# Gated cross-attention with a routed feed-forward: the bias copy, the low parts and the last up products are put in another order

### What is the reference?

```python
# x (64, 64, 128); context (64, 64, 128); H = 128, E = 64 experts of width 64, a shared one of width 256
def xattn(query, key, value, mask):             # one head of 8, tiled 16 times ahead of Wout
    q, k, v = query @ Wq + bq, key @ Wk + bk, value @ Wv + bv
    s = einsum('bqd,bkd->bqk', q, k) / sqrt(128)
    s = (s - mean(s)) / (std(s, ddof=1) + 1e-8) + where(mask, -1e-32, 0)
    return tile(softmax(s) @ v, (1, 1, 16)) @ Wout + bout

def ffn(x):
    scores = sigmoid(x @ router_w.T)            # 64 experts in 8 groups
    sfc = scores + correction_bias
    # a group's score is the sum of its two largest; 4 groups stay, then the 8 largest of their experts
    # combine = 2.5 * scores of those 8, divided by their sum
    routed = sum over e of combine[:, e] * (relu(x @ up_w[e]) ** 2 @ down_w[e])
    return routed + relu(x @ shared_up_w) ** 2 @ shared_down_w

x = x + tanh(g_xattn) * xattn(layernorm(x), context, context, mask)
x = x + tanh(g_ffn) * ffn(layernorm(x))
```

### Which lines change?

- DVE: the copy of bias_c stood before the softmax scaling and now stands behind the copies of pT; the rw_lo difference moves from there to before the softmax sums.
- ACT: the second copy of the values goes behind the exps, up_high(1) behind the copies of pT, up_high(2) behind the squares, up_high(3) behind the load of the sigmoid's table.
- PE: the second x2h product goes behind the value products, and two fillers instead of three stand before the transposes.
- Low parts: GpSimd does pieces 0 and 1, then rstd2, piece 3, the DMA issues, piece 4 after step 12 and piece 5 after step 17 of the routing, and pieces 6 to 8 after the first gate. Piece 2 is done on DVE, before v2.
- Loop j = 5 has the up products of pairs 13 and 14, and j = 6 those of 15 and 16 (before: one in each of j = 5 to 8). The relus on ACT follow the same table.

```diff
@@ -106,14 +106,15 @@
 
 
 AHEAD = 8
-UP_AFTER = {k: AHEAD + k for k in range(NPAIR - AHEAD)}
+UP_AFTER = {0: (8,), 1: (9,), 2: (10,), 3: (11,), 4: (12,), 5: (13, 14), 6: (15, 16)}
 ROUTED_WEIGHTS = 6
 SHARED_WEIGHTS = 2
 SQ_EARLY = 5
 SQ_LEAD = 6
 WARM = 8
-BETWEEN = 3
-UP_LO_EARLY = 4
+BETWEEN = 2
+UP_LO_EARLY = 2
+MAX_STEPS = (12, 17)
 UP_HI_ACT = 6
 LO_LAG = 3
 NG_T = 5
@@ -385,17 +386,22 @@
             pool.wait_ge(s_pn, 2)
             for p in range(UP_LO_EARLY):
                 up_low(pool, p)
+
+            pool.wait_ge(s_v2, 1)
+            pool.tensor_tensor(rstd2[:], v2[:], neg_half[:], ALU.pow).then_inc(s_rstd2, 1)
+            up_low(pool, UP_LO_EARLY + 1)
             rest = slice(UP_PIECES[UP_HI_ACT].start, NU)
             pool.dma_start(up_hi[:, rest, :], up[:, rest, :]).then_inc(l_uphi, 16)
-
-            pool.wait_ge(s_v2, 1)
-            pool.tensor_tensor(rstd2[:], v2[:], neg_half[:], ALU.pow).then_inc(s_rstd2, 1)
-            up_low(pool, UP_LO_EARLY)
             for c, units in enumerate(DN_CHUNKS):
                 pool.dma_start(dn_hi[:, split(units), :], dn[:, units, :]).then_inc(l_dnhi[c], 16)
 
+            for k, steps_done in enumerate(MAX_STEPS):
+
+                pool.wait_ge(s_route, steps_done)
+                up_low(pool, UP_LO_EARLY + 2 + k)
+
             pool.wait_ge(s_g[0], PAIR)
-            for p in range(UP_LO_EARLY + 1, len(UP_PIECES)):
+            for p in range(UP_LO_EARLY + 2 + len(MAX_STEPS), len(UP_PIECES)):
                 up_low(pool, p)
 
             def high(j):
@@ -449,22 +455,24 @@
             act.activation(m2[:, 0:H], m2[:, H:2 * H], ACT.Identity, bias=m_mean[:]).then_inc(s_mc, 1)
             act.copy(rw_hi[:], par("rwT")).then_inc(s_rwhi, 1)
             up_high(0)
-            for i in range(2):
+
+            def values(i):
 
                 act.wait_ge(s_vwp, i + 1)
                 act.copy(vw[:, 2 * i:2 * i + 2, :], vw_ps[i]).then_inc(s_vw, 1)
 
+            values(0)
             for i in range(2):
                 two = slice(2 * i, 2 * i + 2)
                 act.wait_ge(s_z, 2 * (i + 1))
                 act.activation(p_e[:, two, :], z_s[:, two, :], ACT.Exp).then_inc(s_p, 1)
-            up_high(1)
+            values(1)
             act.wait_ge(s_zero, 4)
             for i in range(2):
                 act.wait_ge(s_pTp, i + 1)
                 act.copy(pT[0:SEQ, i, 0, :], pT_ps[i][0:SEQ]).then_inc(s_pT0, 1)
 
-            up_high(2)
+            up_high(1)
             act.wait_ge(s_bias, 1)
             for i in range(2):
                 act.wait_ge(s_x2c, i + 1)
@@ -473,8 +481,9 @@
                 act.wait_ge(s_xlo, i + 1)
                 act.activation(x_sq[:, HALF[i]], x2h_ps[i], ACT.Square, bias=bias_c[:]).then_inc(s_xsq, 1)
 
+            up_high(2)
+            act.preload_act_table_set("sigmoid_and_others")
             up_high(3)
-            act.preload_act_table_set("sigmoid_and_others")
             up_high(4)
             up_high(5)
 
@@ -507,8 +516,8 @@
                     square(done)
                     done += 1
             for k in range(NPAIR):
-                if k in UP_AFTER:
-                    relu(UP_AFTER[k])
+                for j in UP_AFTER.get(k, ()):
+                    relu(j)
                 while done < min(NPAIR, k + SQ_LEAD + 1):
                     square(done)
                     done += 1
@@ -561,8 +570,6 @@
             dve.wait_ge(s_tg, 1)
             dve.wait_ge(s_bop, 1)
             dve.tensor_scalar(bias_o[:], bo_ps, par("bout"), tg[:, 0:1], ALU.add, ALU.mult).then_inc(s_bo, 1)
-            dve.wait_ge(s_bcp, 1)
-            dve.tensor_copy(bias_c[:], bc_ps).then_inc(s_bias, 1)
             dve.wait_ge(s_sigma, 1)
             dve.tensor_scalar(sig_e[:], sigma[:], (SEQ / (SEQ - 1.0)) ** 0.5, SIGMA_EPS * float(H) ** 0.5, ALU.mult,
                               ALU.add).then_inc(s_sige, 1)
@@ -575,6 +582,8 @@
                 dve.scalar_tensor_tensor(out=z_s[:, t, :], in0=z_s[:, t, :], scalar=rz[:, t:t + 1],
                                          in1=mask_t[:, t, :], op0=ALU.mult, op1=ALU.add).then_inc(s_z, 1)
 
+            dve.wait_ge(s_rwhi, 1)
+            dve.tensor_tensor(rw_lo[:], par("rwT"), rw_hi[:].bitcast(F32), ALU.subtract).then_inc(s_rwlo, 1)
             for i in range(2):
                 two = slice(2 * i, 2 * i + 2)
                 dve.wait_ge(s_p, i + 1)
@@ -588,14 +597,15 @@
             for i in range(2):
                 dve.wait_ge(s_pTp, i + 1)
                 dve.tensor_copy(pT[SEQ:P, i, 1, :], pT_ps[i][SEQ:P]).then_inc(s_pT1, 1)
-            dve.wait_ge(s_rwhi, 1)
-            dve.tensor_tensor(rw_lo[:], par("rwT"), rw_hi[:].bitcast(F32), ALU.subtract).then_inc(s_rwlo, 1)
+            dve.wait_ge(s_bcp, 1)
+            dve.tensor_copy(bias_c[:], bc_ps).then_inc(s_bias, 1)
             dve.wait_ge(s_bias, 1)
             for i in range(2):
 
                 dve.wait_ge(s_xhi, i + 1)
                 dve.scalar_tensor_tensor(out=x_lo[:, HALF[i]], in0=x2h_ps[i], scalar=bias_c[:],
                                          in1=x_hi[:, HALF[i]].bitcast(F32), op0=ALU.add, op1=ALU.subtract).then_inc(s_xlo, 1)
+            up_low(dve, UP_LO_EARLY)
             dve.wait_ge(s_ss, 1)
             dve.tensor_scalar(v2[:], ss_ps, 1.0 / H, LN_EPS, ALU.mult, ALU.add).then_inc(s_v2, 1)
             dve.wait_ge(s_lgTp, 1)
@@ -791,8 +801,7 @@
             pe.wait_ge(s_b, 1)
             pe.matmul(m_ps, par("wvT"), par("wout"), start=True, stop=True).then_inc(s_mp, 1)
             pe.matmul(bo_ps, par("wout"), par("bv"), start=True, stop=True).then_inc(s_bop, 1)
-            for i in range(2):
-                pe.matmul(x2h_ps[i], cmat[:], xT[:, HALF[i]], start=True, stop=False)
+            pe.matmul(x2h_ps[0], cmat[:], xT[:, HALF[0]], start=True, stop=False)
 
 
             pe.wait_ge(s_mc, 1)
@@ -803,6 +812,7 @@
                     ins = pe.matmul(vw_ps[i][:, b, :], ctxT_v[:, i, b, :], m2[:], start=True, stop=True)
                 ins.then_inc(s_vwp, 1)
 
+            pe.matmul(x2h_ps[1], cmat[:], xT[:, HALF[1]], start=True, stop=False)
             pe.wait_ge(s_bo, 1)
             pe.matmul(bc_ps, cmat[:], bias_o[:], start=True, stop=True).then_inc(s_bcp, 1)
 
@@ -953,8 +963,8 @@
                 if j == ROUTED_WEIGHTS:
                     routed_weights()
             for j in range(NPAIR):
-                if j in UP_AFTER:
-                    up_product(UP_AFTER[j])
+                for i in UP_AFTER.get(j, ()):
+                    up_product(i)
                 down_product(j)
```

### What did one profiled run look like?

The page is one execution under the profiler, slowest core; times in us unless marked ns, Lnnn a source line. Parts: engine busy times, 40 slices in busy tenths (PEclk is TensorE's granted clock), DMA queues, the critical chain, the costliest instruction groups (busy, mean ns, idle before and its releaser), DMA issues.

```text
span 77.3 us, 1094 instructions; the slowest of 8 cores (74.6 to 77.3 us)
## 1 busy us (share of the span) xinstructions
PE 69.8 (90%) x336; PEld 49.7 (64%) x336; DVE 54.9 (71%) x139; ACT 46.4 (60%) x65; POOL 32.4 (42%) x47
## 2 busy tenths in 40 slices
PE   5999899728989999989999999999999999869970
PEld 2365788317758888578466475577887887538740
DVE  2237470697273989999769779966977979999360
ACT  0606381558993999997999948649559693000000
POOL 5102541019999900009999999900221122200000
PEclk9999999999999999999999999999999999999999
DMA  1869989999817469800000725398527628560004
GB/s 19 242 144 285 227 225 286 288 326 314 310 52 183 156 114 328 303 0 0 0 0 4 271 72 208 133 375 307 189 87 269 233 91 322 199 239 0 8 0 136
DMA packets 4614, 13.43 MB, mean 174 GB/s; under 512 B 768, under 2 KB 1280, under 8 KB 4608
## 3 DMA queue, kind: packets, MB, share of 16 engines
q0 software_dynamic: 2160, 7.87, 29.7%
q1 hardware_dynamic: 2016, 5.01, 21.7%
q10 hardware_dynamic: 432, 0.48, 2.3%
HBM read 7.33 MB, written 0.26 MB: 98 GB/s over the span
## 4 chain that ended last, share of the span: by engine, by line
PE 47%; DVE 19%; issue 11%; POOL 9%; DMA 5%; ACT 4%; ACTq 1%; DVEq 0%; POOLq 0%
PE banks L879 11%; POOL up_lo L324 6%; PE banks L847 6%; PE banks L853 6%; PE banks L848 6%; DMA pa_s<-in_pa 5%; PE banks L891 4%; DVE g_lo L629 4%; PE banks L888 3%; PE banks L887 3%; PE banks L870 2%; DVE own L622 2%; POOL rstd L392 1%; PE banks L758 1%; ACT own L490 1%
## 5 line engine op out<-in xcount | busy, mean ns | idle before, releaser
L324 POOL TENSOR_TENSOR up_lo<-up_raw,up_hi 128x512 fp32r<-128x512 f32 (+1 forms) x9 | 10.8, 1222 | 13.2 <-DVE own L620 7.9
L847 PE MATMUL banks<-x_hi,up_hi 128*128 128x512 f32 x34 | 15.6, 459 | 0.0
L622 DVE TENSOR_TENSOR own<-own,banks 128x1024 f32<-128x1024 f32 x11 | 13.2, 1219 | 2.5 <-ACT own L494 2.4
L490 ACT ACTIVATE own<-banks 128x1024 f32<-128x1024 f32 x13 | 13.1, 1027 | 3.0 <-PE banks L853 3.0
L494 ACT ACTIVATE own<-own 128x1024 f32<-128x1024 f32 x13 | 13.3, 1057 | 0.0
L848 PE MATMUL banks<-x_hi,up_lo 128*128 128x512 f32 x34 | 13.3, 391 | 0.0
L853 PE MATMUL banks<-x_lo,up_hi 128*128 128x512 f32 x34 | 13.3, 395 | 0.0
L879 PE MATMUL banks<-own,dn_raw 128*128 128x512 f32 x20 | 9.4, 592 | 0.0
L629 DVE TENSOR_TENSOR g_lo<-own,g_hi 128x1024 fp32r<-128x1024 f32 x7 | 9.1, 1308 | 0.0
L888 PE MATMUL banks<-g_hi,dn_lo 128*128 128x512 f32 x22 | 8.7, 396 | 0.0
L887 PE MATMUL banks<-g_hi,dn_hi 128*128 128x512 f32 x22 | 8.7, 395 | 0.0
(11 more groups left out here) (151 smaller groups left out, 105.2 us busy)
## 6 DMA issues: line engine op xcount, KB each, us to landing
g_hi<-own POOLq DMA_DIRECT2D x7, 512.0 KB, 2.9
g_hi<-up_raw POOLq DMA_DIRECT2D x4, 512.0 KB, 2.9
up_raw<-in_up SPq DMA_DIRECT2D x2, 512.0 KB, 7.7
dn_raw<-in_dn SPq DMA_DIRECT2D x2, 512.0 KB, 11.9
dn_hi<-in_dn POOLq DMA_DIRECT2D x2, 512.0 KB, 5.9
up_raw<-in_up SPq DMA_DIRECT2D x1, 640.0 KB, 10.6
dn_raw<-in_dn SPq DMA_DIRECT2D x1, 640.0 KB, 12.0
up_hi<-in_up POOLq DMA_DIRECT2D x1, 640.0 KB, 4.5
```

The costliest lines, as they stand in the source:

```text
L324: eng.tensor_tensor(up_lo[:, UP_PIECES[p], :], up_raw[:, UP_PIECES[p], :], up_hi[:, UP_PIECES[p], :].bitcast(F32), ALU.subtract).then_inc( ...
L490: act.activation(act_t[j], h_ps[SLOT_OF[j]], ACT.Relu).then_inc(s_relu, 1)
L622: dve.tensor_tensor(act_t[j], act_t[j], weight.unsqueeze(1).to_broadcast([P, PAIR, NTOK]), ALU.mult).then_inc(s_g[j], PAIR)
L847: pe.matmul(h, up_hi[:, i, :], x_hi[:], start=True, stop=False)
```

### What were the times without the change?

| | |
|---|---|
| time, median of 3 (range) | 79.31 us (79.14 to 79.38) |
| the profiled execution's own time | 79.12 us |
| its span, slowest core (all cores) | 77.3 us (74.6 to 77.3) |
| PE busy | 69.8 us, 90% of the span |
| DVE busy | 54.9 us, 71% |
| ACT busy | 46.4 us, 60% |
| POOL busy | 32.4 us, 42% |
| PE busy from 24.0 to 33.0 us | 8.69 of 9.00 us |
| PE busy from 36.6 to 60.5 us | 23.90 of 23.90 us |
| PE busy from 60.5 to 70.0 us | 8.64 of 9.50 us |
| DVE busy from 60.5 to 70.0 us | 9.08 of 9.50 us |

### Faster or slower?

Change in run time: +1.2%.

| | before | after |
|---|---|---|
| time, median of 5 (range) | 79.38 us (79.14 to 79.59) | 80.74 us (79.93 to 84.14) |
| ratio of the times, 95% interval | | 1.0125 (1.0083 to 1.0166) |
| the profiled execution's own time | 79.12 us | 80.45 us |
| its span, slowest core (all cores) | 77.3 us (74.6 to 77.3) | 78.3 us (76.9 to 78.3) |
| first transpose of the routed weights, slowest core | 33.07 us | 32.37 us |

The kernel became 1.25% slower, about 1.0 us.

What follows compares the result with a forecast made beforehand. TensorE was taken as nearly gapless from the routed weights' transposes on, so gains there reach the end. From 79.31 us, 1.8 gained in front and 1.65 lost at the end gave 79.1 us, range 78.2 to 80.1.

Steps and rivals of the forecast that it cites:

- The end: Last pairs: relu 16 ahead of square 12 puts gate 12 2.79 us later and low 13 about 1.65 us later.
- The front: Attention and routing up to the routed weights' transposes: exp near 12.9, x_hi about 1.5 us earlier, 1.8 us gained there.
- The low parts beside the maxima: Routing: the two GpSimd low parts beside the maxima may stretch some steps; no separate size given.
- Low part 2 on VectorE, ahead of v2: Routing: low part waits for up_high 2 and holds v2; early gain stops at 1.2 us, time 79.8 us.

### Why was the prediction wrong?

The prediction was 79.1 us, within 78.2 to 80.1, with faster as the likeliest side. Measured were 1.0125 times the time before, about 80.4 us, and a median of 80.74 us. It was a sum of a gain of 1.8 us in front and a loss of 1.65 us at the end (79.31 less 1.8 plus 1.65 is 79.16). Measured on the slowest core were a gain of 0.70 us in front and a loss of 1.71 us at the end. The kernel is slower because the last up products and their relus in twos hold ScalarE's squares back, which costs those 1.71 us, and because the front gives back less than half of what was counted on.

**The end, the main cause of the slower time: as predicted.** The step said that ScalarE's order relu 15, relu 16, square 12 holds gate 12 until the product of pair 16 is done, and that VectorE, which has no slack after that, hands the delay on to TensorE: 1.65 us. In the profile the stretch from the routed weights to the last products grew from 39.86 to 41.57 us, 1.71 us, on all eight cores alike. Applied alone to the kernel before, the twos gave a ratio of 1.025 and the same stretch of 41.5 to 41.6 us. Counted from the routed weights, relu 16 started at 24.65 us, where relu 15 had started before (24.69), and gate 12 came 2.74 us later than before, against 2.79 forecast. With the whole change but the ups in ones the stretch was 39.8 to 39.9 us again and the ratio 0.990. And with the ups in twos, but one square after each relu, the stretch was 38.7 us and the ratio 0.974. So it is not the order of the products on TensorE that costs the time, it is the squares that stand in ScalarE's queue behind a relu whose product is not there yet.

**The front: the term of 1.8 us was mis-sized, and this is the step that failed.** At the slowest core the routed weights came 0.70 us earlier (33.07 to 32.37), and the change without the twos was worth 0.8 us of time (1.0% of 79.33). Its first steps already missed. The exps came at 13.45 us, not 12.9, because the first value copy ahead of them in ScalarE's queue waited 1.51 us for the value products (to 12.97). And x_hi moved by 0.52 us, not 1.5. The prediction took the durations of TensorE's products from one core of one profile and moved them as they were. They are not fixed:

| core | value products, us | granted clock, 14 to 18 us | x_hi | routed weights |
|---|---|---|---|---|
| before, 2 | 2.64 | 1.00 | 18.36 | 33.07 |
| before, 4 | 2.81 | 1.00 | 18.33 | 33.05 |
| before, 5 | 1.99 | 0.64 | 15.90 | 31.96 |
| after, 4 | 2.96 | 1.00 | 16.31 | 30.84 |
| after, 1 | 3.78 | 1.00 | 17.84 | 32.37 |
| after, 6 | 1.99 | 0.66 | 15.70 | 31.82 |

The same eight half products take 379 ns each at one rate and 634 ns at the other, and each core passes from the lower to the higher at a moment of its own. In one profile of a kernel with a filler product ahead of the values, a core whose granted clock read 0.50 at that point took the same 634 ns for a product of 256 columns, so the lower rate is the lower of the clock's two levels. Where the rise came early enough in them (core 4, 2.81 before and 2.96 us after) the gain was 2.2 us, more than predicted. Where all eight ran at the lower rate (core 1 after), it was eaten: before, they would have been hidden behind the softmax, for the transposes waited 1.5 us for VectorE; now the softmax is done and the transposes wait for TensorE. With the transposes put in front of the bias product and the second x2h product, a core with the same 3.78 us had x_hi at 16.75 instead of 17.59. And a third kind of core was at full rate from the start of the value products. The slowest of this kind gained almost nothing (31.96 to 31.82): its granted clock was 0.64 before and 0.66 after from 14 to 18 us, and in the two us ahead of that TensorE had been busy for only 0.51 and 1.06 us. What the fall costs shows in the changed kernel with the up products one by one again: three of its cores of this kind had a clock of 0.57 to 0.63 from 14 to 18 us and reached the routed weights at 31.51 to 31.84 us; the fourth kept 1.00 and was there at 29.80. The metric takes the slowest core, so the gain of one kind is cut off where the next kind begins. Even with no core at 3.78 us (the second x2h product put back in front of the values) the last core was at 31.8, a gain of 1.3 us. In no profile did the last core gain 1.8 us; the nearest was 1.7 us (31.4), with the transposes moved up. No run shows what decides which kind a core is, so part of the 0.70 us is the luck of the profiled execution.

Putting both corrected terms together: 0.70 us gained, 1.71 us lost, 1.01 us slower, as the spans have it (77.3 to 78.3 us).

**The low parts beside the maxima: right in kind.** They were said to stretch some steps. Every core shows one: the copy of the four largest group scores (128x16 elements) took 0.95 us on the slowest core after (0.95 to 0.97 on all eight), 0.17 us before. On the slowest core the last of TensorE's own up products started at 31.84 us, and at their usual pace of 0.23 us the transposes could have followed at 32.07; they started at 32.37, so there the copy cost at most 0.30 us. On core 0 TensorE waited 0.87 us for VectorE at that point.

**Low part 2 on VectorE, ahead of v2**, was named as the danger: on the slowest core it waited 1.12 us for up_high(2) and ran from 20.41, and v2 followed at 21.02, 0.44 us earlier than before. The sums of squares had begun at 19.86 and took 1.05 us, so v2 could have been computed at about 20.9: the low part held it by some 0.1 us.

### What carries over to other kernels?

When two products are issued together to feed an engine behind them earlier, look at what stands in that engine's queue: each relu waits for its product at the head, and older work that was ready, here squares 11 and 12, is held behind it. Change both orders together; here the same twos went from a loss of 1.7 us to a gain of 1.1 us. And on several cores, don't size a gain on the slowest core's trace alone: list the cores by kind, and ask which kind will be the slowest afterwards.

### What did the runs show of the hardware?

- TensorE's rate early in the kernel differs from core to core. The column of the granted clock says 1.00 for the slowest core after from 8 to 12 us, while its products of 256 columns take 634 ns each, and 379 ns later or on other cores. So that column does not show the rate at which a core starts; the durations do. It does show a later fall: where it read 0.50 from 8 to 11 us on one core (the kernel with a filler ahead of the values), such products took 634 ns as well. The 1.00 of the slowest core before is no different: from 8 to 12 us its products of 256 columns ahead of the values took 634 to 774 ns. The Trainium skill, "TensorE: Matmul & The Clock Gate", Part 1, section "What's actually happening", says that the unit which watches the activity runs free of the kernel's start, so that the moment of the rise varies; it has 1.2 GHz as the default and 2.4 GHz once busy. The trace agrees that the moment varies: the value products took 1.99, 2.96, 3.13, 3.32 and 3.78 us on cores of one execution. The same section of the Trainium skill gives plus or minus half a microsecond for it; here one core was at the higher rate at 9.1 us and another still at the lower one at 14.4 us, so between the cores the spread is wider, and the measurement decides.
- A pause can be answered late. On core 0 after, which was at full rate at the start of the value products, TensorE was busy for 0.46 of the 2.00 us from 12 to 14 us (its longest idle time there was 1.17 us), and the granted clock was 0.57 from 14 to 18 us, while it was busy for 3.89 of 4.00 us; within that it was 0.50, the lower of its two levels, from 14.50 to 17.50. The windows of that core show it: start and end, length, busy time of PE, PEld, DVE, ACT and POOL, then granted clock, share of the DMA engines and GB/s.

```profile
12.00:14.00 2.00, 0.46 (x2) 0.14 (x1) 1.83 (x10) 1.35 (x4) 0.00 (x0) 1.00 0.96 297
14.00:18.00 4.00, 3.89 (x16) 3.42 (x17) 1.71 (x5) 2.54 (x7) 2.53 (x2) 0.57 0.98 298
18.00:20.00 2.00, 2.00 (x14) 1.47 (x12) 1.25 (x3) 1.97 (x4) 0.45 (x1) 1.00 1.00 355
```

  The fall does not always come. In the eight profiles 32 cores ran all value products at the higher rate; 28 of them had a clock of 0.57 to 0.66 from 14 to 18 us, and four kept 1.00, each of them the first core of its execution at the routed weights. Core 3 of the kernel with the ups in ones is one of the four, with nearly the same work from 12 to 14 us as core 0 above:

```profile
12.00:14.00 2.00, 0.52 (x2) 0.14 (x1) 1.86 (x10) 1.31 (x4) 0.00 (x0) 1.00 1.01 295
14.00:18.00 4.00, 3.62 (x24) 2.83 (x24) 1.80 (x7) 3.29 (x9) 2.54 (x2) 1.00 0.94 320
```

  What decides it was not settled.

- A small copy on VectorE can wait for a whole pass of GpSimd. The timeline of the slowest core after, where the low part starts just ahead of the copy:

```profile
26.35 1.28 POOL L325 TENSOR_TENSOR up_lo<-up_raw,up_hi 128x512 fp32r<-128x512 f32 x1 [0.39 <-DVE gs L650]
26.39 0.29 DVE L680 MAX8 g_sort<-gs 128x8 f32<-128x8 f32 x3
26.71 0.95 DVE L683 COPY g_top<-g_sort 128x16 f32<-128x16 f32 x1
```

  The maxima beside it keep their 0.29 us; the copy ends at 27.66, the low part at 27.63. On all eight cores the copy ends 0.03 or 0.04 us after the low part. The Trainium skill, "SBUF — State Buffer", section "Who interferes with whom", says that a copy can enter a mode in which it needs the port pair that VectorE shares with GpSimd, and that whoever issues first holds it for the whole instruction. The trace agrees: 0.95 us here, 0.17 us for the same copy before with no low part beside it:

```profile
28.20 0.17 DVE L673 COPY g_top<-g_sort 128x16 f32<-128x16 f32 x1
```
